# Loading x first and reading the first q/k weights where they are split, in an attention kernel of two layers

## What was changed

x is loaded in four channel quarters ahead of the weights, the q/k weights in two parts, and the seven constants are issued by ScalarE instead of SyncE. VectorE's statistics wait for the quarters one by one. The q/k weights of heads 0 and 1 are no longer copied into `w_qk`: TensorE reads them in `v_all`, where they are split. Its first products, q and k of head 0, go channel quarter by channel quarter, each behind its own normalized quarter. Of the q/k weights only the first quarter (heads 0 and 1) is split ahead of these; the rest, and the splits of the other weights, come later on ScalarE, VectorE and GpSimd. The store of the high q/k parts no longer waits for the low ones; the stores of the other weights are issued behind the moves of heads 0 and 1.

```diff
-FIRST_PROLOGUE = PROLOGUE[2:4] + PROLOGUE[0:2] + PROLOGUE[4:]
+FIRST_PROLOGUE = (("qk", 1, 0), ("qk", 1, 1)) + tuple(what for what in PROLOGUE if what[0] != "qk")
...
         def _(sp):
...
-            sp.dma_start(wqk_raw, wqk).then_inc(wqk_in, 16)
-            sp.dma_start(x_in[:], x[0]).then_inc(x_loaded, 16)
-            for dst, src in (
-                (cols[:, 0, :], pb), (cols[:, 1, :], norm_w), (cols[:, 2, :], norm_b), (cols[:, 3, :], bv1),
-                (bq_c, bq1), (gamma_c, gamma), (grp[:], group),
-            ):
-                sp.dma_start(dst, src).then_inc(consts_in, 16)
+            for k in range(KT):
+                sp.dma_start(x_in[:, k, :], x[0][:, k, :]).then_inc(x_part_in[k], 16)
+
+            for i, c in enumerate((slice(0, N), slice(N, KT * N))):
+                sp.dma_start(wqk_raw[:, c], wqk[:, c]).then_inc(wqk_in[i], 16)
             sp.dma_start(wv_f[:, 1].rearrange("p k n -> p (k n)"), wv).then_inc(wv_in, 16)
-            sp.dma_start(x_mid[:, 0:2, :].rearrange("p k n -> p (k n)"), wv1).then_inc(w2_in, 16)
+            sp.dma_start(x_mid[:, 0:2, :].rearrange("p k n -> p (k n)"), wv1).then_inc(wv1_in, 16)
...
-            sp.wait_ge(w_split, 1)
-            for h in range(2):
-                for part in range(2):
-                    sp.dma_start(
-                        w_qk[h][:, part].rearrange("p k n -> p (k n)").bitcast(F32),
-                        wqk_parts[part][:, h * KT * P : (h + 1) * KT * P].bitcast(F32),
-                    ).then_inc(wqk_loaded[h], 16)
-            sp.wait_ge(w_split, KT)
-            for part in range(2):
+
+            def store_wqk(part):
                 sp.dma_start(
                     qk_hl[0:HEADS, :, part, :].rearrange("h p n -> p h n"),
                     wqk_parts[part].rearrange("p (h n) -> p h n", h=HEADS).bitcast(F32),
-                ).then_inc(wqk_out, 16)
+                ).then_inc(wqk_out[part], 16)
+
...
                 load_wqk(2)
-                for n in range(NH):
-                    moves(im, 1, n)
+                if im:
+                    for n in range(NH):
+                        moves(im, 1, n)
                 load_wqk(3)
...
-            store_piece(0)
-            store_piece(1)
-            moves(0, 0, 0)
-            store_piece(2)
-            moves(0, 0, 1)
-            store_piece(3)
+            sp.wait_ge(w_hi, KT)
+            store_wqk(0)
+            for n in range(NH):
+                moves(0, 0, n)
+            sp.wait_ge(w_split, KT)
+            store_wqk(1)
+            sp.wait_ge(w_split, KT + 1)
+            sp.dma_start(v_hl.rearrange("p a (k n) -> p a k n", k=KT), w_v[:].bitcast(F32)).then_inc(wv_out, 16)
+            for n in range(NH):
+                moves(0, 1, n)
+            for i in range(KT):
+                store_piece(i)
             sp.wait_ge(w2_split, KT + 1)
             for part, tile in enumerate((wq1_high.bitcast(F32), wq1_raw)):
                 sp.dma_start(qk_hl[HEADS, :, part, :], tile).then_inc(w2_out, 16)
-            sp.wait_ge(w_split, KT + 1)
-            sp.dma_start(v_hl.rearrange("p a (k n) -> p a k n", k=KT), w_v[:].bitcast(F32)).then_inc(wv_out, 16)
-            sp.wait_ge(wqk_out, 2 * 16)
+            for part in range(2):
+                sp.wait_ge(wqk_out[part], 16)
             prologue(0)
...
             invert_deviation(0)
+
+            pool.wait_ge(w_split, KT + 1)
             for i, (raw, high) in enumerate((*zip(w2_raw, w2_high), (wq1_raw, wq1_high))):
...
         def _(act):
             act.sem_inc(t1_drained, 1)
-            act.wait_ge(wqk_in, 16)
-            for i in range(KT):
+            for dst, src in (
+                (grp[:], group), (cols[:, 0, :], pb), (cols[:, 1, :], norm_w), (cols[:, 2, :], norm_b), (cols[:, 3, :], bv1),
+                (bq_c, bq1), (gamma_c, gamma),
+            ):
+                act.dma_start(dst, src).then_inc(consts_in, 16)
+
+            def split_wqk(i):
                 c = slice(i * N, (i + 1) * N)
                 nc.scalar.activation(wqk_high[:, c], wqk_raw[:, c], ACT.Copy).then_inc(w_hi, 1)
+
+            act.wait_ge(wqk_in[0], 16)
+            split_wqk(0)
             act.wait_ge(consts_in, 16 * 7)
...
                 for what in steps:
+                    if steps is FIRST_PROLOGUE and what == ("v", 0):
+                        split_w2(KT // 2, KT + 1)
+                        act.wait_ge(wqk_out[0], 16)
+                    if steps is FIRST_PROLOGUE and what == ("v", 3):
+                        act.wait_ge(wqk_out[1], 16)
...
             for k in range(KT):
                 norm_hi_part(0, k)
+            act.wait_ge(wqk_in[1], 16)
+            for i in range(1, KT):
+                split_wqk(i)
+            for n in range(NH):
+                split_qk(0, 0, n)
             act.wait_ge(wv_in, 16)
             nc.scalar.activation(w_v[:, 0], wv_f[:, 1], ACT.Copy).then_inc(w_hi, 1)
-            act.wait_ge(w2_in, 3 * 16)
-            for raw, high in (*zip(w2_raw, w2_high), (wq1_raw, wq1_high)):
-                nc.scalar.activation(high, raw, ACT.Copy).then_inc(w2_hi, 1)
-            act.wait_ge(wqk_out, 2 * 16)
...
+            act.wait_ge(wv1_in, 16)
+            split_w2(0, KT // 2)
+            act.wait_ge(w2_in, 2 * 16)
             prologue(0, FIRST_PROLOGUE)
...
         def _(dve):
...
                 nc.vector.tensor_scalar(var_c, bank["s1"][:, HALF : HALF + KT], EPS, None, ALU.add).then_inc(var_ready, 1)
+                if im == 0:
+                    split_wqk_lo(0)
                 dve.wait_ge(rstd_ready, im + 1)
...
             for k in range(KT):
                 norm_lo_part(0, k)
+            for n in range(NH):
+                lo_qk(0, 0, n)
+            for i in range(1, KT):
+                split_wqk_lo(i)
             dve.wait_ge(w_hi, KT + 1)
             nc.vector.tensor_tensor(w_v[:, 1], wv_f[:, 1], w_v[:, 0].bitcast(F32), ALU.subtract).then_inc(w_split, 1)
...
             def prologue(im, steps):
-                pe.wait_ge(norm_lo, (im + 1) * KT)
+                if steps is FIRST_PROLOGUE:
+                    pe.wait_ge(w_split, 1)
+                    for k in range(KT):
+                        pe.wait_ge(norm_lo, k + 1)
+                        for n in range(NH):
+                            qk_part(0, 0, n, k)
+                else:
+                    pe.wait_ge(norm_lo, (im + 1) * KT)
```

More of the change, by code:

```diff
@@ L285, in attention_kernel @@
         drained = {n: sem(f"{n}_drained") for n in USES}
-        wqk_in, wv_in, w2_in = sem("wqk_in"), sem("wv_in"), sem("w2_in")
+        wqk_in = [sem(f"wqk_in{i}") for i in range(2)]
+        wv_in, wv1_in, w2_in = sem("wv_in"), sem("wv1_in"), sem("w2_in")
+        x_part_in = [sem(f"x_part_in{k}") for k in range(KT)]
         w_hi, w_split, w2_hi, w2_split = sem("w_hi"), sem("w_split"), sem("w2_hi"), sem("w2_split")
-        wqk_out, wv_out, w2_out = sem("wqk_out"), sem("wv_out"), sem("w2_out")
+        wqk_out, wv_out, w2_out = [sem(f"wqk_out{i}") for i in range(2)], sem("wv_out"), sem("w2_out")
         consts_in, ones_set, x_loaded, mid_loaded = sem("consts_in"), sem("ones_set"), sem("x_loaded"), sem("mid_loaded")
@@ L696, in _ @@
                 nc.gpsimd.tensor_tensor(raw, raw, high.bitcast(F32), ALU.subtract).then_inc(w2_split, 1)
-            pool.wait_ge(wqk_out, 2 * 16)
+            for part in range(2):
+                pool.wait_ge(wqk_out[part], 16)
             tiles = v_all[:].rearrange("p (j c) -> p j c", j=ST)
@@ L861, in _, with split_w2 @@
                 norm_hi_part(0, k)
+            act.wait_ge(wqk_in[1], 16)
[3 more added lines that the diff above has]
+                split_qk(0, 0, n)
             act.wait_ge(wv_in, 16)
             nc.scalar.activation(w_v[:, 0], wv_f[:, 1], ACT.Copy).then_inc(w_hi, 1)
-            act.wait_ge(w2_in, 3 * 16)
-            for raw, high in (*zip(w2_raw, w2_high), (wq1_raw, wq1_high)):
-                nc.scalar.activation(high, raw, ACT.Copy).then_inc(w2_hi, 1)
-            act.wait_ge(wqk_out, 2 * 16)
+            def split_w2(start, stop):
+                pieces = (*zip(w2_raw, w2_high), (wq1_raw, wq1_high))
+                for raw, high in pieces[start:stop]:
+                    nc.scalar.activation(high, raw, ACT.Copy).then_inc(w2_hi, 1)
+            act.wait_ge(wv1_in, 16)
+            split_w2(0, KT // 2)
+            act.wait_ge(w2_in, 2 * 16)
             prologue(0, FIRST_PROLOGUE)
@@ L1009, in _, with split_wqk_lo @@
                 dve.sem_inc(drained[n], 1)
-            for i in range(KT):
+            def split_wqk_lo(i):
                 c = slice(i * N, (i + 1) * N)
@@ L1114, in prologue @@
                             full_max(im, 0, 0)
-            dve.wait_ge(x_loaded, 16)
             for i in range(KT * NH):
+                if i % NH == 0:
+                    dve.wait_ge(x_part_in[i // NH], 16)
                 last_stats = statistics(i)
@@ L1313, in image @@
                         if i == min(STATS_AT):
```

(15 more changed lines are left out.)

## The computation

```python
# x: (8, 512, 32, 32) float32, so 8 images of 512 channels and N = 1024 positions
# layer 0: group norm, 8 heads of attention, projection, residual
xn = group_norm(x, norm_w, norm_b)                    # 32 groups, eps 1e-5
q, k, v = split(einsum('bchw,oc->bohw', xn, qkv_w))   # per head: 64 rows each of q, k, v
attn = softmax(einsum('bct,bcs->bts', q * s, k * s))  # s = 64 ** -0.25
x = einsum('bchw,oc->bohw', einsum('bts,bcs->bct', attn, v), proj_w) + proj_b + x
# layer 1: one attention with 64 shared rows for q and k (one weight, Wq), 512 rows of v, residual
g = einsum('dc,bcn->bdn', Wq, x) + bq
x = gamma * einsum('bcj,bij->bci', Wv @ x + bv, softmax(g.T @ g)) + x
...
```

## The kernel as it stood

| what | before |
|---|---|
| time, median of 3 | 2809.61 us |
| time of the profiled execution | 2811.18 us |
| span of the profiled execution | 2808.2 us |
| granted TensorE clock, mean | 0.997 |
| busy: TensorE matmul / VectorE / ScalarE / GpSimd | 98% / 78% / 61% / 46% |
| TensorE busy in 0 to 20, 20 to 30, 30 to 40 us | 0, 1.15, 7.03 us |
| TensorE busy in 40 to 70, 70 to 80, 80 to 160 us | 29.97, 5.01, 80.0 us |

### Its profile

The page is one execution under the profiler, slowest core; times in us unless marked ns, Lnnn a source line. Parts: engine busy times, 40 slices in busy tenths (PEclk is TensorE's granted clock), DMA queues, the critical chain, the costliest instruction groups (busy, mean ns, idle before and its releaser), DMA issues.

```text
span 2808.2 us, 35925 instructions
## 1 busy us (share of the span) xinstructions
PE 2748.5 (98%) x11712; PEld 2178.2 (78%) x11712; DVE 2177.5 (78%) x3454; ACT 1704.3 (61%) x2251; POOL 1303.7 (46%) x1031
## 2 busy tenths in 40 slices
PE   5999999999999999999999999999999999999997
PEld 4777887778877788777887778877788777887786
DVE  5788768887788877888768887688776887778875
ACT  3677437774377743776437764487644775457753
POOL 2576016760277502774037740377313772147711
PEclk9999999999999999999999999999999999999999
DMA  8354323532235322453124441245313443135420
GB/s 310 94 128 99 109 75 82 135 89 100 75 95 132 104 76 75 104 133 103 67 83 121 112 128 38 83 128 128 112 43 91 121 124 103 46 91 135 105 61 30
DMA packets 171353, 285.54 MB, mean 102 GB/s; under 512 B 71584, under 2 KB 71712, under 8 KB 167712
## 3 DMA queue, kind: packets, MB, share of 16 engines
q1 hardware_dynamic: 171168, 283.25, 36.1%
HBM read 135.08 MB, written 28.02 MB: 58 GB/s over the span
## 4 chain that ended last, share of the span: by engine, by line
PE 94%; DMA 2%; DVE 1%; ACT 1%; POOL 1%; issue 1%; SPq 1%; POOLq 0%; DVEq 0%; ACTq 0%
PE ps_s L1432 10%; PE ps_s L1433 9%; PE ps_misc L1426 8%; PE ps_acc L1532 7%; PE ps_acc L1492 7%; PE ps_misc L1374 6%; PE ps_misc L1376 6%; PE ps_misc L1375 6%; PE ps_s L1375 4%; PE ps_s L1374 4%; PE ps_s L1376 4%; PE ps_acc L1693 2%; PE ps_misc L1693 2%; PE ps_acc L1684 2%; PE ps_acc L1683 2%; PE ps_misc L1683 2%
## 5 line engine op out<-in xcount | busy, mean ns | idle before, releaser
L836 ACT ACTIVATE eh<-ps_s 128x1024 fp32r<-128x1024 f32 (+1 forms) x640 | 602.1, 941 | 479.3 <-PE ps_s L1433 474.7
L1096 DVE TENSOR_REDUCE mx_half<-ps_misc 128x1 f32<-128x512 f32 x992 | 681.5, 690 | 241.6 <-PE ps_misc L1426 210.8
L1151 DVE TENSOR_TENSOR el<-ps_s,eh 128x512 fp32r<-128x512 f32 x1024 | 694.3, 681 | 38.6 <-ACT ps_s L839 37.8
L839 ACT ACTIVATE ps_s<-ps_s 128x1024 f32<-128x1024 f32 (+1 forms) x640 | 599.1, 936 | 0.0
L1432 PE MATMUL ps_s<-q_hh,k_hl 128*128 128x512 f32 x896 | 367.1, 410 | 10.1 <-DMA q_lm<-mx 7.0
L1433 PE MATMUL ps_s<-q_lm,k_h 65*128 65x512 f32 x896 | 356.2, 398 | 0.0
L1492 PE MATMUL ps_acc<-eh,v_all 128*128 128x512 f32 x896 | 354.6, 396 | 0.0
L721 POOL TENSOR_TENSOR e_add<-e_add,eh 128x512 f32<-128x512 f32 x224 | 288.8, 1289 | 74.6 <-ACT eh L836 65.6
L721 POOL TENSOR_TENSOR hf<-hf,eh 128x512 f32<-128x512 f32 x224 | 289.0, 1290 | 35.7 <-ACT eh L836 23.1
L1426 PE MATMUL ps_misc<-k_hl,q_hh 128*128 128x512 f32 x736 | 288.4, 401 | 1.1 <-DVE mx_half L1096 1.1
L1532 PE MATMUL ps_acc<-el,v_all 128*66 128x512 f32 x896 | 279.3, 393 | 0.0
(11 more groups left out here) (175 smaller groups left out, 5544.7 us busy)
## 6 DMA issues: line engine op xcount, KB each, us to landing
w_qk<-qk_hl SPq DMA_DIRECT2D x70, 512.0 KB, 4.3
w_v<-v_hl SPq DMA_DIRECT2D x22, 1024.0 KB, 5.4
x_in<-in_x SPq DMA_DIRECT2D x8, 2048.0 KB, 8.0
x_mid<-in_x SPq DMA_DIRECT2D x32, 512.0 KB, 3.6
out<-x_mid SPq DMA_DIRECT2D x16, 1024.0 KB, 4.3
ha_other<-ha SPq DMA_DIRECT2D x112, 128.0 KB, 3.2
ha<-rden_row SPq DMA_DIRECT2D x112, 128.0 KB, 3.1
k_hl<-q_hh SPq DMA_DIRECT2D x96, 128.0 KB, 2.3
```

The lines of the kernel that those rows point to most:

```text
L836: nc.scalar.activation(eh[i % 2][:, 0:width], src, ACT.Exp, scale=scale).then_inc(e_hi, 1)
L839: nc.scalar.activation(src, src, ACT.Exp, scale=scale).then_inc(e_full, 1)
L1096: drain(nc.vector.reduce_max(mx_half[h % 2][:, t, n : n + 1], misc(pair), AX_X), what)
L1151: low = nc.vector.tensor_tensor(el[i % 2][:, c], bank[S[j % 2]][:, c], eh[i % 2][:, c].bitcast(F32), ALU.subtract)
```

## Expected

TensorE was taken to bound the kernel behind the first image's start; scores starting near 71 or 72 us instead of 76.85 us gain 5 to 6 us, giving 2803.5 us, range 2796 to 2808.5.

## On the chip

Run time stayed within half a per cent, up by 0.37%.

The changed kernel takes 2820.4 us (median of 6 runs, 2819.11 to 2821.75), the kernel before beside it 2809.96 us (2806.86 to 2812.1): a ratio of 1.0037 with a 95% interval of 1.0027 to 1.0047. It became slower by 10.4 us.

A forecast was written before the change was run, and what follows sets the result against it.

The forecast's parts named there:

- the start that I had forecast: TensorE's first product, ahead of the first image's attention: claimed to start near 23.4 us instead of 32.97 us.
- the landing of the constants: Start of the kernel: constants leave from another engine, x lands first, so statistics start near 10 us, 6 us earlier.
- the time from the first q/k result to the row: SyncE's queue from near 32 us: 7, 12, 4 and 17 us, so scores can start near 71 or 72 us.
- The start of the first image decides, and what follows keeps its length: Behind the first image's start TensorE runs without a break, so any gain or loss there goes straight to the end.
- TensorE starts after the first normalized quarter instead of the fourth, 3.6 us: First q/k products: TensorE no longer waits for three of four quarters of 4.86 us, gaining 3.6 us.
- 2.6 us of new waiting for the value weights: TensorE's 38.9 us of work before the scores: VectorE makes the weights' low part later, adding some 2.6 us.
- the last term: End of SyncE's sequence: 17 us for 4.5 MB of stores, 1 MB of reloaded weights and the twin, at about 400 GB/s.
- It would end slower, near 2813 us: Rival case: stores behind head 1's moves keep twin and maxima from landing until 80 us; slower had chance 0.06.

## Looking back

### Why the prediction was wrong

I forecast 2803.5 us, a gain of 5 to 6 us; measured were 2820.4 us against 2809.96. **The main cause is the order of issues in SyncE's program.** The first scores wait for a row of maxima of 2 KB. The change puts the stores of the split weights (4.5 MB), the reloads of the q/k weights of two later heads (1 MB), the last copies of heads 0 and 1 (their twins) and this row behind the moves of head 1, copies between partitions that wait for landings behind 4 MB of other stores. The queue runs nearly dry meanwhile (106 GB/s from 58 to 65 us), the row is issued at 78.60 us instead of 71.92 and lands at 87.65 instead of 76.76, and the scores and all that follows start 10.9 us later. Of these, 9.8 us lie between the first q/k result and the landing of the row (38.6 us before, 38.19 to 76.76 us; 48.4 us after, 39.29 to 87.65 us), and 1.1 us in the first q/k result itself.

With the stores, head 0's twin and the row put ahead of head 1's moves and nothing else changed, the kernel took 2808.73 us, a ratio of 1.0002 (0.9992 to 1.0011) to the kernel before instead of 1.0037. The order alone, put into the kernel before, made that one 2816.12 us, a ratio of 1.0024 (1.0014 to 1.0035). And the start that I had forecast doesn't outweigh it: with the constants issued first, by SyncE ahead of x, the first product came at 23.24 us (forecast 23.4), the way from the first q/k result to the row's landing still took 47.2 us, and the kernel took 2811.89 us, 1.0006 (0.9997 to 1.0016), no faster than before.

Two steps of the prediction failed, the landing of the constants and the time from the first q/k result to the row. Step by step:

- *The start of the first image decides, and what follows keeps its length.* Right: from the first scores to the end, eight kernels took 2728.2 to 2731.8 us.
- *The constants, issued by another engine, land so early that the statistics start near 10 us.* Wrong by 7.6 us: the last constant landed at about 17.3 us, later than the 15.74 us of before, and the statistics started at 17.63 us. The constants' landings took 2.9 us for the first and 13.3 us for the last, beside SyncE's loads (7.25 MB in all): from 10 to 16 us the two queues moved one small packet for each large one, 240 and 249. Issued ahead of x by SyncE, each landed within 1.7 to 2.1 us. The Trainium skill states the rule, on the page "DMA: Bandwidth & Descriptors", section "Issuing engines are not separate DMA queues": DMAs of several engines "will ultimately run on the same 16 DMA engines and interleave with each other, regardless of the engine that started them". The trace agrees, with its packets in turn and with the last constant's 13.3 us beside the loads and 2.1 us ahead of them.
- *TensorE starts after the first normalized quarter instead of the fourth, 3.6 us.* Right: it starts at 31.87 us, while the four quarters run to 35.4. But the normalization begins 2.4 us later than before (27.59 against 25.15 us): 1.6 us from the constants, and 0.8 us from GpSimd's small power operation, which takes 1.87 us with VectorE's new weight split beside it, where it took 1.03. So the first product came only 1.1 us earlier, not 9.6. The first q/k result even came 1.1 us later (39.29 against 38.19 us), since both halves of q and k now advance together.
- *2.6 us of new waiting for the value weights, TensorE's work done near 65 us.* Near in size by luck: three new waits of 0.73, 0.55 and 0.76 us, of which only the second is for the value weights. The last matmul ahead of the scores starts at 73.37 us, 2.1 us later than before: from the first to the last it took 3.2 us longer, 2.0 of them these waits.
- *From the first q/k result to the row: 7 us to the 4 MB, 12 us for it, 4 us of moves, 17 us for stores, reloads and twin, 40 in all.* The mechanism was right and the last term too small. Measured from 39.3 us: 7.3, 14.3, 3.3 and 23.4 us, 48.4 in all. I sized the last term by bytes at 400 GB/s. The trace has 375 GB/s until 78 us and then 205, and SyncE needed 14.4 us to issue what stands ahead of the row, each store from the fourth on taking 1.1 to 1.4 us where an issue into a queue with room takes 0.4 to 0.6. Why the rate fell after 78 us stays open.
- *It would end slower, near 2813 us, if the stores behind head 1's moves kept the row from landing until 80 us.* I gave "slower" a chance of 0.06; this is what came, and larger: 87.65 us.

The two mis-sized steps, 7.3 us on the first q/k result (39.3 instead of 32 us, with the constants 7.6 us late) and 8.4 us on the way from there to the row, are together 15.7 of the 16 us by which the scores missed the forecast 71 to 72 us.

What remains is not a total of bytes in the queue: with stores, twin and row ahead and the statistics ahead of the wait for the constants, the scores started at 73.49 us, 4.8 us earlier than with stores, twin and row ahead alone, and the kernel took 2805.7 us (0.9985, 0.9975 to 0.9995). So the rest of the change (x first, weights read where they are split) is worth little by itself until the constants no longer hold it back. Left open: the 5 us wait ahead of the scores that stays even there, in which the row stands behind the stores in the queue; whether the stores would leave earlier if GpSimd split earlier, which was not tried alone; and the mended order together with the constants first, which was not tried either.

### What to carry to other kernels

An issuing program is a chain of waits: before a wait in it is moved ahead of other issues, list every transfer that then stands behind it, and ask which of them the bottleneck needs first; here a 2 KB row stood behind 4.5 MB of stores and behind two waits for copies of a head that was not yet needed. A transfer that gates a chain has to be ahead of the bulk in the queue; giving it to another issuing engine didn't help beside bulk loads (13.3 us to landing, against 2.1 us ahead of them). Time saved at the head of a chain (1.1 us at the first product here) is worth nothing where a later link of the same chain grows by more.

### What the runs showed of the hardware that was not expected

Small DMAs beside bulk loads from another engine's queue got slower one by one: seven constants of 64 KB to 0.5 KB, issued between 0.8 and 4.5 us, landed after 2.9, 4.0, 5.5, 7.0, 7.9, 11.3 and 13.3 us, against 1.7 to 2.1 us ahead of the loads. The trace shows how: the constants are cut into 1008 packets, and the DMA engines took about one of them for each packet of the loads (240 and 249 from 10 to 16 us), however small the one and large the other (under 0.01 MB and 2.32 MB).

An issue by SyncE itself takes 0.4 to 0.6 us into a queue with room and 1.1 to 1.4 us behind a backlog of stores, up to 2.6 us with the stores, the twin and the row put ahead of head 1's moves; in the kernel before one load of 1 MB took 3.2 us to issue and two stores of 2 MB 9.3 us. The bytes ahead alone don't decide it: the changed kernel's 7.25 MB of loads were issued at 0.4 to 0.6 us each. A row of 2 KB landed 7.3 to 9.7 us after its issue behind such a backlog, and 4.84 us in the kernel before.
